# Cosine- and sine-weighted key averages as one 96-column block on TensorE

**Profiler page.** The page is one execution under the profiler, slowest core; times in us unless marked ns, Lnnn a source line. Parts: engine busy times, 40 slices in busy tenths (PEclk is TensorE's granted clock), DMA queues, the critical chain, the costliest instruction groups (busy, mean ns, idle before and its releaser), DMA issues.

```text
span 1539.3 us, 21213 instructions; the slowest of 8 cores (1527.8 to 1539.3 us)
## 1 busy us (share of the span) xinstructions
PE 1351.5 (88%) x7883; PEld 652.0 (42%) x7883; DVE 554.8 (36%) x887; ACT 365.0 (24%) x654; POOL 225.5 (15%) x193
## 2 busy tenths in 40 slices
PE   2267895688887999999999999999999999999993
PEld 1134473244444444444444444444444444444441
DVE  5647704687553100014123023123032132032187
ACT  4547523455555311110100100100100100100132
POOL 1022402043322300000000000000000000000067
PEclk9999977698786999999999999999999999999997
DMA  9978305821200894750840930921912913801167
GB/s 236 268 199 252 114 2 144 137 110 68 98 29 29 141 166 64 123 96 1 136 84 1 155 64 7 169 44 25 167 28 40 156 24 57 149 14 28 26 218 234
DMA packets 45522, 157.89 MB, mean 103 GB/s; under 512 B 5360, under 2 KB 16240, under 8 KB 38000
## 3 DMA queue, kind: packets, MB, share of 16 engines
q0 software_dynamic: 31696, 86.72, 35.3%
q1 hardware_dynamic: 13728, 69.83, 13.4%
HBM read 226.48 MB, written 16.78 MB: 158 GB/s over the span
## 4 chain that ended last, share of the span: by engine, by line
PE 76%; DMA 10%; issue 5%; DVE 4%; ACT 4%; POOL 0%; DVEq 0%; POOLq 0%; ACTq 0%; SPq 0%
PE PSA L842 27%; PE PSA L827 25%; PE PSA L569 5%; PE PSA L593 5%; PE PSA L525 4%; DMA arena<-wu 4%; DMA arena<-xb 3%; DMA arena<-we 2%; DMA arena<-wq 2%; PE PSA L518 1%; PE PSA L650 1%; PE PSA L558 1%; PE PSA L745 1%; PE PSA L747 1%; PE PSA L586 1%
## 5 line engine op out<-in xcount | busy, mean ns | idle before, releaser
L842 PE MATMUL PSA<-arena 128*128 128x512 bf16 x2048 | 445.0, 379 | 6.1 <-DVE arena L1024 4.8
L827 PE MATMUL PSA<-arena 128*128 128x512 bf16 x2048 | 443.9, 379 | 2.2 <-ACT arena L1109 1.1
L842 PEld LDWEIGHTS PSA<-arena 128*128 128x128 bf16 x2048 | 200.1, 98 | 249.7 <-issue 10.9
L827 PEld LDWEIGHTS PSA<-arena 128*128 128x128 bf16 x2048 | 200.1, 98 | 244.8 <-issue 4.4
L1035 DVE TENSOR_TENSOR arena<-PSA,arena 128x512 f32<-128x512 f32 x256 | 176.7, 690 | 231.4 <-PE PSA L842 231.3
L1248 ACT ACTIVATE arena<-PSA 128x1024 bf16<-128x1024 f32 x64 | 65.5, 1024 | 771.8 <-PE PSA L827 771.8
L1024 DVE TENSOR_TENSOR arena<-arena 128x1024 bf16<-128x1024 bf16 x64 | 44.3, 692 | 501.2 <-ACT arena L1248 501.2
L593 PE MATMUL PSA<-arena 128*128 128x512 bf16 x384 | 104.2, 400 | 17.8 <-DMA arena<-wq 14.7
L569 PE MATMUL PSA<-arena 128*128 128x512 bf16 x512 | 111.6, 380 | 1.6 <-DMA arena<-we 1.6
L494 POOL DMA_DIRECT2D arena<-wu x59 | 31.3, 530 | 431.5 <-PE PSA L827 431.5
L855 DVE BATCH_NORM_STATS2 stat<-arena 128x6 f32<-128x512 f32 x128 | 78.9, 679 | 28.7 <-DMA arena<-xb 28.7
(11 more groups left out here) (129 smaller groups left out, 984.3 us busy)
## 6 DMA issues: line engine op xcount, KB each, us to landing
arena<-xb SPq DMA_DIRECT2D x40, 1024.0 KB, 11.4
arena<-wu POOLq DMA_DIRECT2D x64, 512.0 KB, 13.9
arena<-wd POOLq DMA_DIRECT2D x8, 4096.0 KB, 30.6
arena<-we POOLq DMA_DIRECT2D x4, 2048.0 KB, 25.7
x1sp<-arena SPq DMA_DIRECT2D x8, 1024.0 KB, 3.9
arena<-x1sp SPq DMA_DIRECT2D x8, 1024.0 KB, 7.8
out<-arena SPq DMA_DIRECT2D x14, 512.0 KB, 3.8
arena<-wq POOLq DMA_DIRECT2D x8, 512.0 KB, 15.2
```

The costliest lines, as they stand in the source:

```text
L827: op = e.matmul(pv(512 * pb, 512), wub[m % NWU][:, k, :], xn2Tv[:, k, 512 * seg:512 * (seg + 1)], start=(k == 0), stop=(k == KD - 1))
L842: op = e.matmul(pv(512 * (4 + c), 512), hv[:, k, 128 * tt:128 * (tt + 1)], wdb[g % 2][:, k, 512 * c:512 * (c + 1)], start=(k == 0), stop=( ...
```

**Starting point.**

| what | value |
|---|---|
| time, median of 3 runs | 1543.24 us |
| profiled execution's own time | 1541.2 us |
| span of its slowest core (core 5) | 1539.3 us |
| spans of the 8 cores | 1527.8 to 1539.3 us |
| TensorE busy | 1351.5 us (88% of the span), 7883 products |
| VectorE, ScalarE, GpSimd busy | 36%, 24%, 15% |
| the 512 small products of the pooled keys (L650) | first start 196.2 us, last start 214.0 us |
| VectorE's last combining instruction (L945) | starts 214.98 us, 0.25 us |

**Task.**

```python
def _rope(x, pos, base):
    ...
    cos, sin = (jnp.cos(ang), jnp.sin(ang))
    x1, x2 = jnp.split(x, 2, axis=-1)
    return jnp.concatenate([x1 * cos - x2 * sin, x2 * cos + x1 * sin], axis=-1)
...
k_geo = _rope(k_geo, pos, ROPE_BASE)
remote = Tq - LW                       # 4096 - 1024
nblk = remote // MB                    # 48 blocks of 64
pool = lambda a: jnp.concatenate([a[:, :, :remote].reshape(Bq, HKV, nblk, MB, a.shape[-1]).mean(axis=3), a[:, :, remote:]], axis=2)
k_sem2, k_geo2, v2 = (pool(k_sem), pool(k_geo), pool(v))
scores = jnp.einsum('bhqd,bhkd->bhqk', q_sem, k_sem2) * (1.0 / jnp.sqrt(float(DS))) + jnp.einsum('bhqd,bhkd->bhqk', q_geo, k_geo2) * (1.0 / jnp.sqrt(float(DG)))
```

**Modification.** The cosine and the sine averages of one frequency lie side by side in XP. They now go through one product of 96 weight columns, into 96 rows of PSUM: the cosine block in rows 0 to 47, the sine block in rows 48 to 95. VectorE copies all 96 rows into a new tile kps, its halves exchanged and the first one negated, so that the sine rows hold what has to be added; it copies the cosine rows into kp. The transposing product of kp is followed by a second one that adds the sine rows of kps, with a 96 x 48 selecting matrix instead of the identity. ScalarE's copy of the sine block and its tile gsb are gone.

```diff
@@ host_shared_weights
-    emat = np.zeros((128, 128), np.float32)
+    emat = np.zeros((128, 128 + NPOOL), np.float32)
     emat[:NPOOL, :NPOOL] = np.eye(NPOOL)
     emat[:NPOOL, NPOOL] = 1.0
     emat[:, 64 + NPOOL] = 1.0
+    emat[NPOOL:2 * NPOOL, 128:] = np.eye(NPOOL)
@@ build_program
+        XPk = av(112, KD * XPW, BF16).rearrange("p (k n) -> p k n", k=KD)
-        gsb = own("gsb", 128, F32)
+        kps = own("kps", 256, BF16)
@@ tensor_program
                             if s > PPSTEP:
-                                e.wait_ge(s_gs, 1)
-                                e.wait_ge(s_kp, 3)
+                                e.wait_ge(s_vp, 1)
+                                e.wait_ge(s_kp, 5)
...
                     for i in range(16):
-                        for cs in range(2):
-                            for k in range(KD):
-                                geo = wkvb[:, k, 0:256].rearrange("p (j x) -> p j x", j=HKV)[:, :, 32:64] \
-                                    .rearrange("p j (t d) -> p t j d", t=2)[:, :, :, i]
-                                op = e.matmul(pv(2048 + 128 * cs + 8 * i, 8, 0, NPOOL), XP[:, k, 1 + 2 * i + cs, :],
-                                              geo, start=(k == 0), stop=(k == KD - 1))
+
+                        for k in range(KD):
+                            geo = wkvb[:, k, 0:256].rearrange("p (j x) -> p j x", j=HKV)[:, :, 32:64] \
+                                .rearrange("p j (t d) -> p t j d", t=2)[:, :, :, i]
+                            op = e.matmul(pv(2048 + 8 * i, 8, 0, 2 * NPOOL),
+                                          XPk[:, k, NPOOL * (1 + 2 * i):NPOOL * (3 + 2 * i)],
+                                          geo, start=(k == 0), stop=(k == KD - 1))
                     op.then_inc(s_pp)
...
                     else:
-                        e.wait_ge(s_kp, 3)
+                        e.wait_ge(s_kp, 5)
                         for jj in range(2):
-                            op = e.matmul(pv(3584 + 64 * jj, NPOOL), kp[0:NPOOL, 128 * jj:128 * jj + 128],
-                                          identb[0:NPOOL, 0:NPOOL], start=True, stop=True)
+                            e.matmul(pv(3584 + 64 * jj, NPOOL), kp[0:NPOOL, 128 * jj:128 * jj + 128],
+                                     identb[0:NPOOL, 0:NPOOL], start=True, stop=False)
+                            op = e.matmul(pv(3584 + 64 * jj, NPOOL), kps[0:2 * NPOOL, 128 * jj:128 * jj + 128],
+                                          ematb[0:2 * NPOOL, 128:128 + NPOOL], start=False, stop=True)
                     op.then_inc(s_b7)
@@ vector_program, step PPSTEP + 1
-                    cosp = pv(2048, 128, 0, NPOOL).rearrange("p (i t j) -> p t j i", i=16, t=2)
-                    sinp = gsb[0:NPOOL, :].rearrange("p (i t j) -> p t j i", i=16, t=2)
+                    ksv = kps[0:R, :].rearrange("p (j x) -> p j x", j=HKV)
+                    prod = pv(2048, 128, 0, R).rearrange("p (i t j) -> p t j i", i=16, t=2)
                     e.wait_ge(s_pp, 3)
-                    e.wait_ge(s_gs, 1)
+                    e.wait_ge(s_vp, 1)
+                    e.memset(ksv[:, :, 0:32], 0.0).then_inc(s_kp)
                     e.tensor_copy(kpv[:, :, 0:32], pv(2560, 128, 0, NPOOL).rearrange("p (j x) -> p j x", j=HKV)
                                   ).then_inc(s_kp)
-                    e.tensor_tensor(out=kpv[:, :, 32:48], in0=cosp[:, 0], in1=sinp[:, 1],
-                                    op=ALU.subtract).then_inc(s_kp)
-                    e.tensor_tensor(out=kpv[:, :, 48:64], in0=cosp[:, 1], in1=sinp[:, 0],
-                                    op=ALU.add).then_inc(s_kp)
+                    e.tensor_scalar(out=ksv[:, :, 32:48], in0=prod[:, 1], scalar1=-1.0, scalar2=None,
+                                    op0=ALU.mult).then_inc(s_kp)
+                    e.tensor_copy(ksv[:, :, 48:64], prod[:, 0]).then_inc(s_kp)
+                    e.tensor_copy(kpv[:, :, 32:64].rearrange("p j (t i) -> p t j i", t=2),
+                                  prod[0:NPOOL]).then_inc(s_kp)
@@ scalar_program
                     e.copy(out=V2v[0:NPOOL, 8, :], in_=pv(2560 + 128, 256, 0, NPOOL)).then_inc(s_vp)
-                    e.wait_ge(s_pp, 3)
-                    e.copy(out=gsb[0:NPOOL, :], in_=pv(2048 + 128, 128, 0, NPOOL)).then_inc(s_gs)
```

More of the change, by code:

```diff
@@ L155, in build_program @@
         ("wu", [NM_UP, 128, KD, 128]), ("wd", [NM_UP, 128, D]), ("we", [KD, 128, D]),
-        ("ident", [128, 128]), ("emat", [128, 128]), ("vscale", [128, 1]), ("lsrep", [128, H]),
+        ("ident", [128, 128]), ("emat", [128, 128 + NPOOL]), ("vscale", [128, 1]), ("lsrep", [128, H]),
         ("pool", [128, NTR * KINDS]),
@@ L170, in own @@
             return stack.enter_context(nc.sbuf_tensor(name, [128, n], dt))
-        identb, ematb = own("identb", 128, BF16), own("ematb", 128, BF16)
+        identb, ematb = own("identb", 128, BF16), own("ematb", 128 + NPOOL, BF16)
         misc = own("misc", 2 * NTR * KINDS + 4 * 768, U8)
@@ L264, in build_program @@
         s_kr, s_qr, s_b7, s_b7e = sem("s_krope"), sem("s_qrope"), sem("s_b7"), sem("s_b7e")
-        s_pp, s_vp, s_gs, s_kp, s_vm, s_vme = (sem("s_pp"), sem("s_vp"), sem("s_gs"), sem("s_kp"),
+        s_pp, s_vp, s_kp, s_vm, s_vme = (sem("s_pp"), sem("s_vp"), sem("s_kp"),
                                                sem("s_vm"), sem("s_vme"))
@@ L934, in vector_program @@
                 if s == PPSTEP + 1:
+                    R = 2 * NPOOL
                     kpv = kp[0:NPOOL, :].rearrange("p (j x) -> p j x", j=HKV)
-                    cosp = pv(2048, 128, 0, NPOOL).rearrange("p (i t j) -> p t j i", i=16, t=2)
-                    sinp = gsb[0:NPOOL, :].rearrange("p (i t j) -> p t j i", i=16, t=2)
+                    ksv = kps[0:R, :].rearrange("p (j x) -> p j x", j=HKV)
+                    prod = pv(2048, 128, 0, R).rearrange("p (i t j) -> p t j i", i=16, t=2)
                     e.wait_ge(s_pp, 3)
-                    e.wait_ge(s_gs, 1)
+                    e.wait_ge(s_vp, 1)
+                    e.memset(ksv[:, :, 0:32], 0.0).then_inc(s_kp)
                     e.tensor_copy(kpv[:, :, 0:32], pv(2560, 128, 0, NPOOL).rearrange("p (j x) -> p j x", j=HKV)
                                   ).then_inc(s_kp)
-                    e.tensor_tensor(out=kpv[:, :, 32:48], in0=cosp[:, 0], in1=sinp[:, 1],
-                                    op=ALU.subtract).then_inc(s_kp)
-                    e.tensor_tensor(out=kpv[:, :, 48:64], in0=cosp[:, 1], in1=sinp[:, 0],
-                                    op=ALU.add).then_inc(s_kp)
+                    e.tensor_scalar(out=ksv[:, :, 32:48], in0=prod[:, 1], scalar1=-1.0, scalar2=None,
[3 more added lines that the diff above has]
+                                  prod[0:NPOOL]).then_inc(s_kp)
             for i in range(2):
```

**Estimate beforehand.** TensorE alone was taken to set the time in the block of small products. 1543.2 - 11.4 (block) - 1 (half of the clock's 2) + 0.3 (added instructions) = 1531 us, range 1526 to 1539.

**Effect.** Run time stayed within half a per cent, up by 0.22%.

The changed kernel takes 1546.61 us against 1543.45 us before (medians of 17 runs each, pairs on the same chips). The ratio is 1.0022, interval 1.0013 to 1.003: some 3.4 us slower. Forecast were 1531 us.

The account below looks back on a forecast made before the run.

Parts of the forecast that it names:

- So width does not set the pace.: Block of small products on TensorE: 96 weight columns cost no more than 48, so 6.3 us instead of 17.75, 11.4 less.
- The strongest way to the other side: Small-product block: loading 96 columns takes twice that of 48, 18 us, time unchanged at 1543.5 us; no separate chance given.
- 0 to 0.5 us: Two added VectorE instructions of some 0.2 us, replacing the wait for ScalarE's copy beside the key projection: this much added time.
- All that follows ... should move up by the whole amount.: Everything behind the small-product block hangs on its chain of waits and starts earlier by the block's whole gain, 11.4 us.
- the clock's term: Projections behind the block: if TensorE's clock stays up, about 2 us more are saved; half of that, 1 us, was counted.

**Why the prediction was wrong.**

**The main cause.** Two things made the outcome. The block of small products was halved in number and hardly got shorter, 17.4 us instead of 17.9 in the mean of the cores, because a product with 96 weight columns takes up to twice the time of one with 48. And the two instructions that the change adds on VectorE made the wide attention longer, which begins some 75 us after them: TensorE spends more of it at half clock, and it takes 214.3 us instead of 210.7. The first ate the gain, the second made the loss. With two memsets moved from VectorE to GpSimd, so that VectorE's count was that of before, the same change stood at a ratio of 1.0008 (0.9999 to 1.0017) and its wide stage took 209.7 us. With two idle VectorE memsets added to the kernel before, and nothing of the change, the kernel was slower by 1.0029 (1.0018 to 1.004) and the stage took 216.5 us.

**The step that failed: "So width does not set the pace."** The prediction took the pace of the gate's products (128 weight columns, 8 moving, 25 ns at full clock) as a bound for 96 columns, and got 6.3 us for the block. It was no bound. 256 products of 48, 96 and 128 columns took 7.9, 17.4 and 6.8 us. At the 1.2 GHz level one of each costs 40, 80 and 27 ns, at the 2.4 GHz level 27, 46 and 27. So the price rises from 48 columns to 96 and drops at 128. The Trainium skill gives a reason, in "TensorE: Matmul & The Clock Gate", section "Weight-path perf modes — Fast Weight Load (FWL) and DoubleRow": the fast load is on "when the number of weights is 128 and the input dtype is not FP32". The three blocks agree with that rule. The same page, "LDWEIGHTS (loading the stationary operand)", gives columns divided by 1.2 in nanoseconds, an estimate of 40 and 80 ns for 48 and 96. The half level agrees (40.0 and 80.0); the full level doesn't (26.7 and 46.1), and there the measurement decides.

**A misread row.** The prediction divided 2 us by the 82 and 54 products that a window counts, and got 24 and 37 ns. The count includes products that began before the window. From start to start it is 26.7 and 40.0 ns. This made the block too short by 0.5 us even for the quick load (256 x 26.7 ns are 6.8 us, which the 128-column block took), a small part of the miss.

**What the rows before could have told.** The 48-column products cost 40 ns at half clock and 26.7 at full, so something in them scaled with the clock. It was not the 8 moving columns: with 128 weight columns and the same 8, the pace is 26.7 ns at both levels. The gate's products were read at full clock alone, where their 25 ns lie close to the 26.7 of 48 columns. That two widths have nearly the same pace there did not bound a third.

**The strongest way to the other side was half of what happened.** It was named (the load of 96 columns takes twice that of 48, 18 us for the block, and the time unchanged at 1543.5), and discarded on the pace of the gate's products. For the block it was right. It had the time unchanged and no longer wide stage.

**The clock.** The prediction left open whether the clock would fall as it had, and took 1 us off for the half chance that it would not. It fell, and on the core shown 2.4 us into the block instead of 5.5. Over the cores it fell 2.3 to 5.5 us into the block, against 4.3 to 5.7 before. Whether the slower products bring the fall forward is not shown; with 256 products of 48 columns it came after 2.5 us on one core too. The products behind the block again ran at half clock, 3.41 us for eight, so the 1 us was not won.

**VectorE's two instructions, "0 to 0.5 us".** On the spot that was right: block to narrow attention takes 39.4 us against 39.5. What was missed is not a wait but their count, and it costs in a stage that begins some 75 us later. No row near the change shows it.

**"All that follows ... should move up by the whole amount."** With 128 weight columns, the last 32 of them read by nobody, the block lost 11 us and the kernel 0.55% of its time (interval 0.21 to 0.88%), some 8.5 us; its wide stage ran 3.2 us longer than in the trace of before, and the stretch behind that 2.2 us longer. So the chain did hand the gain on, but not the whole of it. Of the prediction's error of 15.6 us, the block makes some 11 (0.4 us won instead of 11.4), the wide stage 3.6 and the clock's term 1, the stages taken in the mean of the cores.

**What stays open.** How two more instructions of VectorE lengthen the wide stage was not settled. VectorE stands still once for some 0.35 us in that stage, with no releaser in the trace, and what this stall is stays unknown. Where it lies ahead of a large TENSOR_SCALAR in the fourth step (the kernel before, also with a wider emat or a delay, and the change with VectorE's count put back) the wide stage took 209.1 to 210.7 us in the mean, at a granted clock of 0.83 or 0.84. Where it lies one instruction earlier (the change, its 48-column cut, and the kernel before with two memsets) it took 214.3 to 216.5, at 0.80 or 0.81. But the kernel with 128 columns, which adds three instructions, shows no stall at either place on any core, and its stage took 213.9 us at 0.805. So the long stage goes with the added instructions in every trace, and not always with a stall that the trace shows. Single cores also depart from the means: with the change, two of the eight took 209.1 and 209.3 us. Nor was it settled by what steps hundredths of a microsecond in the fourth step become a later recovery of the clock some 35 us on.

**What to carry to other kernels.**

Merging small products pays by what one of them costs afterwards, and with few moving columns that was the weight load here. Of the widths measured, 96 was the dearest, and filling it up to 128 with columns that nobody reads made this block 2.5 times quicker. A pace from another shape is a bound only where the two are compared at the clock level and in the regime that will hold. To read a pace from windows, take the difference of two of them: the count of one includes what began before it.

Where a stage runs between the two clock levels, a change of 0.2% may come from a shift in the streams ahead of it; count the instructions of each engine, and compare with a control that adds only the count.

**What the runs showed of the hardware that was not expected.**

- A product with 128 weight columns and 8 moving ones keeps 26.7 ns at the half level too, where one with 48 weight columns takes 40.0 and one with 96 takes 80.0.
- Two memsets of 32 columns on an engine off the path cost 4.5 us in 1540, with ratio 1.0029 (1.0018 to 1.004).
- The granted clock can differ over a whole stage, 0.85 against 0.79 for the same products on core 1, without a different wait of TensorE at its start: 207.0 against 218.0 us.
